# P transposed by VectorE, and PV as 32x64 products: previous keys first, then own keys

**Profiler page.** How to read it: one execution, slowest core, us unless ns; L and a number is a source line. 1 busy time by engine, 2 the same in 40 slices (tenths; PEclk the granted TensorE clock), 3 DMA queues, 4 the chain that set the end, 5 groups by cost and what they waited for, 6 DMA issues and landing times. The chain is left out here.

```text
span 3464.4 us, 162598 instructions
## 1 busy us (share of the span) xinstructions
PE 3295.8 (95%) x64545; PEld 2420.1 (70%) x64545; DVE 2657.1 (77%) x3954; ACT 2427.6 (70%) x4543; POOL 2461.7 (71%) x2109
## 2 busy tenths in 40 slices
PE   4557999999999999999999999999999999999996
PEld 3444777777777777777777777777777777777775
DVE  5656877877878778778778778778778778777784
ACT  3334777777777777777777777777777777777774
POOL 1216777777777777777777777777777777777773
PEclk9778999999999999999999999999999999999998
DMA  3002222223222223222223222223222223222221
GB/s 98 13 5 63 60 65 58 57 66 93 56 64 62 56 61 99 56 58 68 56 58 99 60 58 63 61 58 94 65 58 58 66 58 88 66 61 56 62 64 49
DMA packets 148071, 217.66 MB, mean 63 GB/s; under 512 B 31013, under 2 KB 48563, under 8 KB 148025
## 3 DMA queue, kind: packets, MB, share of 16 engines
q1 hardware_dynamic: 148026, 217.08, 23.4%
HBM read 24.01 MB, written 4.21 MB: 8 GB/s over the span
## 5 line engine op out<-in xcount | busy, mean ns | idle before, releaser
L424 POOL TENSOR_TENSOR rsum<-rsum,rn 128x1024 f32<-128x1024 f32 x384 | 726.8, 1903 | 416.2 <-DVE rn L834 416.1
L416 POOL TENSOR_TENSOR rsum<-prod 128x512 f32<-128x512 f32 x768 | 971.5, 1276 | 40.6 <-DVE prod L811 29.2
L811 DVE TENSOR_TENSOR prod<-gp,tables 128x1024 f32<-128x1024 f32 x768 | 920.0, 1218 | 33.2 <-ACT sq L556 21.8
L1036 PE MATMUL gp<-wqkv,yT 128*128 128x512 f32 x1536 | 799.5, 603 | 2.1 <-DVE prod L811 1.4
L556 ACT ACTIVATE sq<-gp 128x512 f32<-128x512 f32 x768 | 459.8, 599 | 171.0 <-PE gp L1036 146.4
L430 POOL TENSOR_TENSOR pr<-pr,pinv 128x1024 f32<-128x1024 f32 x192 | 365.3, 1903 | 211.1 <-DVE pinv L857 211.1
L564 ACT ACTIVATE qT<-tp 128x512 f32<-128x512 f32 x384 | 229.3, 597 | 394.4 <-PE tp L1046 394.2
L1046 PEld LDWEIGHTS tp<-ident,rsum 128*128 128x128 f32 x3072 | 369.0, 142 | 162.9 <-ACT qT L564 64.7
L1046 PE MATMUL tp<-ident,rsum 128*128 128x128 f32 x3072 | 469.2, 275 | 4.2 <-POOL rsum L424 2.4
L818 DVE TENSOR_REDUCE n<-sq 128x16 f32<-128x1024 f32 x384 | 457.4, 1212 | 11.0 <-ACT sq L556 0.4
L1091 PEld LDWEIGHTS zp<-wo,oT 128*128 128x128 f32 x3072 | 375.4, 193 | 92.9 <-issue 92.3
(11 more groups left out here) (241 smaller groups left out, 5058.8 us busy)
## 6 DMA issues: line engine op xcount, KB each, us to landing
vw<-v SPq DMA_DIRECT2D x1152, 128.0 KB, 2.3
vw<-v SPq DMA_DIRECT2D x576, 64.0 KB, 2.1
wqkv<-in_L_ffn_Wqkv SPq DMA_DIRECT2D x24, 256.0 KB, 4.0
wqkv<-in_L_ffn_Wqkv SPq DMA_DIRECT2D x6, 512.0 KB, 4.4
wo<-in_L_ffn_Wo SPq DMA_DIRECT2D x24, 128.0 KB, 2.9
x<-in_L_attn_x SPq DMA_DIRECT2D x4, 512.0 KB, 8.8
out<-x SPq DMA_DIRECT2D x4, 512.0 KB, 4.4
x<-in_L_ffn_W SPq DMA_DIRECT2D x1, 2046.0 KB
```

Of the source, the lines that this page charges most:

```text
L416: nc.gpsimd.tensor_tensor(rsum[:, c].rearrange("p (h x d) -> p h x d", x=2, d=DH // 2), straight, crossed[:, :, ::-1, :], ALU.add).then_in ...
L424: nc.gpsimd.tensor_tensor(both, both, rn[:, 2 * i * HPC:(2 * i + 2) * HPC, None].to_broadcast([P, 2 * HPC, DH]), ALU.mult).then_inc(rot_do ...
L811: nc.vector.tensor_tensor(prod[:, c % 2].rearrange("p (w h d) -> p w h d", w=2, d=DH), G[c % 2][:, None, :].to_broadcast([P, 2, CH]).rearr ...
L1036: last = mm(G[c % 2], yT[:, s, 0:P], wqkv[:, CHUNK_COL[c]:CHUNK_COL[c] + CH], start=True, stop=True)
```

**Timings so far.**

| | us |
|---|---|
| time, median of 2 (3467.43 to 3469.16) | 3468.3 |
| the profiled execution's own time | 3466.16 |
| its span in the trace | 3464.4 |
| TensorE busy | 3295.8 (95%) |
| VectorE busy | 2657.1 (77%) |
| GpSimd busy | 2461.7 (71%) |
| ScalarE busy | 2427.6 (70%) |

**Reference program.**

```python
def local_attention(q, k, v):
    ...
    bk2, bv2 = (look(bk), look(bv))      # [previous window, own window] on the key axis
    ...
    sim = jnp.einsum('bhwie,bhwje->bhwij', bq, bk2) * QK_SCALE
    sim = jnp.where(mask, -jnp.finfo(sim.dtype).max, sim)
    attn = jax.nn.softmax(sim, -1)
    out = jnp.einsum('bhwij,bhwje->bhwie', attn, bv2)
    return out.reshape(b, h, n, d)
...
for i in range(DEPTH):
    x = attn_layer(shift_tokens(x), Wqkv[i], q_scale[i], k_scale[i], Wo[i]) + x
    x = ffn_layer(shift_tokens(x), ln_g[i], ln_b[i], W1[i], b1[i], W2[i], b2[i]) + x
```

**Modification.**

- VectorE transposes P (`p_turn` now on its queue) in one instruction of 128x1024, which turns each 32x32 block in place. The eight TensorE transposes and ScalarE's copy of P are gone.
- PV runs on 32x64 array tiles: products of 32 keys, first all with the preceding 32 keys (`vp`, V moved by one window), then all with the own 32 keys (`vo`), which add to the first in PSUM. There are 128 fp32 products a tile instead of 64. Each of the four windows writes its own PSUM bank.
- Scores and PV share four PSUM banks (`xp`): scores use the first two, PV all four. The waits follow from that.
- V is copied by DMA to `vo` and `vp` in 5 transfers for a sequence instead of 18.
- The order of the steps in the frames of TensorE, VectorE, ScalarE and GpSimd is another one, and the pipeline is one frame deeper (`AHEAD` 3 instead of 2).

```diff
-AHEAD = 2
+AHEAD = 3
...
-        gp, tp, sp_, po, zp = ps("gp", 2), ps("tp", 1), ps("simp", 2), ps("po", 2), ps("zp", 1)
-        bank = [gp[:, 0], gp[:, 1], tp[:, 0], sp_[:, 0], sp_[:, 1], po[:, 0], po[:, 1], zp[:, 0]]
+        gp, tp, xp, zp = ps("gp", 2), ps("tp", 1), ps("xp", 4), ps("zp", 1)
+        bank = [gp[:, 0], gp[:, 1], tp[:, 0], xp[:, 0], xp[:, 1], xp[:, 2], xp[:, 3], zp[:, 0]]
...
-        G, T, SIM, PO, Z = bank[0:2], bank[2], bank[3:5], bank[5:7], bank[7]
+        G, T, SIM, PV, Z = bank[0:2], bank[2], bank[3:5], bank[3:7], bank[7]
...
             def bands(q, s):
...
-                for ab in range(2):
-                    low, head = ab * DH, slice(ab * CH, (ab + 1) * CH)
-                    for w in range(1, WINS):
-                        sp.dma_start(vw[low:low + BAND, s, w], v[(w - 1) * WIN:(w + 1) * WIN, s, head]).then_inc(vw_in[s], 16)
-                    sp.dma_start(vw[low + WIN:low + BAND, s, 0], v[0:WIN, s, head]).then_inc(vw_in[s], 16)
-                    if s:
-                        sp.dma_start(vw[low:low + WIN, 1, 0], v[P - WIN:P, 0, head]).then_inc(vw_in[1], 16)
+                sp.dma_start(vo[:, s], v[:, s]).then_inc(vw_in[s], 16)
+                sp.dma_start(vp[WIN:P, s], v[0:P - WIN, s]).then_inc(vw_in[s], 16)
+                if s:
+                    sp.dma_start(vp[0:WIN, 1], v[P - WIN:P, 0]).then_inc(vw_in[1], 16)
...
-            def pt_copy(q, s):
-                act.wait_ge(pturn_done, q * 2 + (s + 1 + CR))
-                act.wait_ge(pv_done, q * 2 + (s + CR))
-                nc.scalar.activation(pT[:].rearrange("p (b c) t -> p b (c t)", b=2), po[:], ACT.Copy).then_inc(pt_copied, 1)
-
             def o_copy(q, s):
...
-                nc.scalar.activation(oT[:].rearrange("p (b c) t -> p b (c t)", b=2), po[:], ACT.Copy).then_inc(o_copied, 1)
+                nc.scalar.activation(oT[:].rearrange("p c (w j) -> p w c j", j=WIN),
+                                     xp[:, :, 0:PAIRS * WIN].rearrange("p w (c j) -> p w c j", j=WIN), ACT.Copy).then_inc(o_copied, 1)
...
+            def p_turn(q, s):
+                dve.wait_ge(norm_done, q * 2 + (s + 1 + CR))
+                dve.wait_ge(pv_done, q * 2 + (s + CR))
+                nc.vector.transpose(pT[:].rearrange("p a b -> p (a b)"), pr[:, s].rearrange("p c n -> p (c n)")).then_inc(tr_done, 1)
...
-            def p_turn(q, s):
-                pe.wait_ge(norm_done, q * 2 + (s + 1 + CR))
-                for c in range(PAIRS):
-                    last = nc.tensor.transpose(PO[c // 4][:, c % 4 * P:(c % 4 + 1) * P], pr[:, s, c, :], ident[:])
-                last.then_inc(pturn_done, 1)
-
             def outputs(q, s):
+                tile = q * 2 + s
                 pe.wait_ge(vw_in[s], q * VW_PER_TILE[s] + (VW_PER_TILE[s] + CR))
-                pe.wait_ge(pt_copied, q * 2 + (s + 1 + CR))
+                pe.wait_ge(tr_done, tile + (1 + CR))
                 pe.sem_inc(pv_begun, 1)
-                for c in range(4):
-                    for w in range(WINS):
-                        col = slice(c * P + w * WIN, c * P + (w + 1) * WIN)
-                        for g in range(2):
-                            for ab in range(2):
-                                rows, to, pair = slice(ab * DH, (ab + 1) * DH), (g + ab) % 2 * DH, c + 4 * g
-                                last = mm(PO[ab][to:to + DH, col], vw[rows, s, w, pair * DH:(pair + 1) * DH],
-                                          pT[rows, pair, w * WIN:(w + 1) * WIN], start=True, stop=True, skip_group_check=True)
+                for half, src in enumerate((vp, vo)):
+                    for c in range(PAIRS):
+                        for ab in range(2):
+                            at = ab * CH + c * DH
+                            for w in range(WINS):
+                                rows = slice(w * WIN, (w + 1) * WIN)
+                                last = mm(PV[w][ab * DH:(ab + 1) * DH, c * WIN:(c + 1) * WIN], src[rows, s, at:at + DH],
+                                          pT[rows, 4 * c + 2 * ab + half, :], start=(half == 0 and c == 0), stop=(half == 1 and c == PAIRS - 1), skip_group_check=True)
                 last.then_inc(pv_done, 1)
```

More of the change, by code:

```diff
@@ L29 @@
 KQ = 4
-AHEAD = 2
+AHEAD = 3
 LOADED = 3
-WO_LOADS = 64
+WO_LOADS = 16
 MASKED = -1.0e25
@@ L129, in build @@
         v = sb("v", [P, 2, INNER])
-        vw = sb("vw", [P, 2, WINS, CH])
+        vb = sb("vb", [P, 2, 2, INNER])
+        vo, vp = vb[:, 0], vb[:, 1]
         nmax = sb("nmax", [P, H])
@@ L201, in build @@
             sem(n) for n in ("sims_done", "max_done", "sub_done", "exp_done", "sum_done", "inv_done", "norm_done"))
-        pturn_done, pt_copied, pv_done, o_copied, wo_done, x_upd = (
-            sem(n) for n in ("pturn_done", "pt_copied", "pv_done", "o_copied", "wo_done", "x_upd"))
+        tr_done, pv_done, o_copied, wo_done, x_upd = (
+            sem(n) for n in ("tr_done", "pv_done", "o_copied", "wo_done", "x_upd"))
         w1g_done, w1c_mm, w1c_done, bias_mm, bias_done, vw_zero = (
@@ L451, in frame @@
             def frame(q):
-                ahead, new, one, two = (has(q + 1), has(q), has(q - 1), has(q - 2))
-                if one:
+                new, one, two, three = (has(q), has(q - 1), has(q - 2), has(q - 3))
+                if two:
+                    rotate(q - 2, 1, 0)
+                if new:
+                    load_x(q, 0)
+                if one:
+                    rotary_sum(q - 1, 0, 0)
+                if two:
+                    rotate(q - 2, 1, 1)
+                if one:
+                    rotary_sum(q - 1, 0, 1)
@@ new lines, in frame @@
+                if two:
+                    normalise(q - 2, 0)
+                if one:
+                    rotary_sum(q - 1, 0, 2)
+                    rotary_sum(q - 1, 0, 3)
+                if three:
+                    ffn_rstd(q - 3)
+                if one:
+                    rotate(q - 1, 0, 0)
+                    rotate(q - 1, 0, 1)
+                    rotary_sum(q - 1, 1, 0)
+                    rotary_sum(q - 1, 1, 1)
+                if three:
+                    ffn_residual(q - 3)
@@ L454, in frame @@
+                if two:
+                    normalise(q - 2, 1)
+                if one:
+                    rotary_sum(q - 1, 1, 2)
                     rotary_sum(q - 1, 1, 3)
-                    rotate(q - 1, 1, 0)
-                    rotate(q - 1, 1, 1)
                 if new:
[L458 to L486, removed]
+                    load_x(q, 1)
+                if three:
+                    ffn_gated(q - 3, 0)
+                    ffn_gated(q - 3, 1)
             pool.wait_ge(b1_out, 16 * DEPTH)
-            nc.gpsimd.memset(vw[:, 0, 0, :], 0.0).then_inc(vw_zero, 1)
+            nc.gpsimd.memset(vp[0:WIN, 0], 0.0).then_inc(vw_zero, 1)
@@ L496, in _ @@
         def _(act):
-            for s in (yT_ready, sq_done, ln_done, y0_done, t_copied, v_done, exp_done, pt_copied, o_copied,
+            for s in (yT_ready, sq_done, ln_done, y0_done, t_copied, v_done, exp_done, o_copied,
                       f_yT, f_ss, f_gelu, f_hTc):
@@ L632, in frame @@
             def frame(q):
-                ahead, new, one, two = (has(q + 1), has(q), has(q - 1), has(q - 2))
+                new, one, two, three = (has(q), has(q - 1), has(q - 2), has(q - 3))
+                if one:
+                    square(q - 1, 0, 1)
+                if two:
+                    t_copy(q - 2, 1, 0)
+                    exps(q - 2, 0)
+                if three:
+                    o_copy(q - 3, 1)
+                if one:
+                    square(q - 1, 0, 2)
+                    square(q - 1, 0, 3)
@@ new lines, in frame @@
+                if two:
+                    t_copy(q - 2, 1, 1)
+                    t_copy(q - 2, 1, 2)
+                if three:
+                    ffn_y_copy(q - 3)
+                if one:
+                    guess_log(q - 1, 0)
+                if two:
+                    t_copy(q - 2, 1, 3)
+                if three:
+                    ffn_squares(q - 3)
+                if one:
+                    guess_exp(q - 1, 0)
+                    v_copy(q - 1, 0)
+                    square(q - 1, 1, 0)
+                    t_copy(q - 1, 0, 0)
@@ L634, in frame @@
                 if new:
-                    square(q, 0, 0)
+                    y_copy(q, 0)
                 if one:
-                    exps(q - 1, 0)
-                if new:
-                    square(q, 0, 1)
+                    t_copy(q - 1, 0, 1)
+                    square(q - 1, 1, 1)
+                if two:
+                    exps(q - 2, 1)
                 if one:
-                    t_copy(q - 1, 1, 0)
+                    t_copy(q - 1, 0, 2)
                 if two:
-                    o_copy(q - 2, 1)
@@ L644, in frame @@
-                if new:
-                    square(q, 0, 2)
-                    square(q, 0, 3)
+                    o_copy(q - 2, 0)
                 if one:
```

(288 more changed lines are left out.)

112 lines of the change are left out of this document (8 added, 104 removed).

**Forecast.** The prediction took TensorE to bound the kernel: 3468 us, less 90 us for transposes removed net of costlier PV, plus 12 us for waits and the deeper pipeline's ends, gave 3390 us, range 3290 to 3490 us.

**After the run.** Slower: a run takes 40.5% more time than it did.

The kernel after takes 4871.26 us (median of 2, 4866.82 to 4875.71) against 3468.3 us: a ratio of 1.405, interval 1.402 to 1.409. The change made the kernel 1403 us slower.

The account below looks back on a forecast made before the run.

Parts of the forecast that it names:

- the new cost of the PV products: TensorE, PV: 256 products on eight array tiles take 1.99 to 2.78 us a tile, leaving 169 to 17 us gained.
- worst case: TensorE, PV: 256 products at 15.5 ns take 3.97 us a tile, ending near 3680 us; slower by over 2%: 0.15.
- The pace of PV: TensorE, PV on eight array tiles: 7.8 to 10.9 ns a product, with 2.4 us a tile taken as the estimate.
- 0.47: TensorE, us gained a tile: 0.88 for the removed transposes less 0.41 for more PV, 90 us in all.
- The transpose of P: VectorE: one transpose of 1024 elements takes 1.22 us, adding 235 us and bringing VectorE to about 85% of the span.
- the 12 us: Waits between scores and PV on shared PSUM banks, plus the deeper pipeline's ends: 12 us added.
- TensorE was the bound before: TensorE, middle window: busy all 1000 us, so work removed is worth its full length until VectorE or a new wait takes over.
- The removed transposes: TensorE: the eight transposes of P take 0.88 us for each of 192 tiles, 169 us in all.

**Why the prediction was wrong.**

**The main cause.** The change doubles the PV products, and with them TensorE's loop body grows from 1391 to 1873 instructions, in a count of the built programs. That body no longer stays in the engine's instruction store. Each pass fetches it again: the trace has 860 instruction fetches of 16.4 KB where it had 26, and TensorE stands still in PV, in the scores and at the loop's start, four gaps of 1.3 to 2.8 us in one pass. What shows that this is the cause is one pair of runs: with two of eight score pairs left out, so that the body has 1745 instructions, the kernel after took 3570 us with 38 fetches; with the very same loop moved by 100 instructions that run once before it, it took 4776 us with 857. Apart from these 100 instructions the two differ only in where the loop lies among the blocks of 256 instructions in which it is fetched, and that cost 1206 us: by the count, the loop touches seven blocks in the fast form and eight in the slow one. And the kernel before, which has neither the new tiles nor the new order, took 4892 us instead of 3468 us once its own PV was doubled to give 1903 instructions.

The Trainium skill (Runtime: NRT & Kernel Launch, section Instruction fetch mechanics) says that TensorE's instruction store holds 128 KiB, 2048 instructions, and is refilled in blocks of 16 KiB, 256 instructions. The trace agrees on the block: 14.09 MB in 860 fetches, and breaks 256 instructions apart. On the size the runs leave something open. A body that touches seven blocks was kept, and one that touches eight was fetched again in 9 fetches a pass, as if one block past the loop's end were needed as well. But the kernel before with PV doubled, whose body touches nine blocks by the count, also had some 9 fetches a pass (862 against 26 without the doubling, in 92 repeated passes), so the extra block is not shown. The same section says that the cost of crossing a block is mostly hidden. Here the trace disagrees: a gap inside PV lasted 2.35 us.

**The clock.** The gaps cost more than their length. After a gap of 2.35 us in which TensorE did nothing, the clock was 0.51, the 1.2 GHz level, for the next 3 us, and a chunk took 2.08 us that takes 1.02 us at 2.4 GHz. Over the middle 1000 us the granted clock was 0.86, where the kernel before had 1.00. The fall goes with the gaps: with the shorter loop body it was 1.00 again. It did not come after every gap: after the one of 2.76 us the clock was still 1.00. How the loss divides is an estimate from the waits and the busy time. The gaps are 506 of the 3000 us from 400 to 3400 us, in 63 passes: 8.0 us a pass, some 740 of the 1403 us in the 92 passes of the loop. TensorE's own work took some 39 us a pass (821 of 1000 us busy, 47.6 us a pass) against 32.4 us with the shorter loop body (971 of 1000, 33.4 us a pass), of which the left-out scores are 0.6 us; the other 6 us a pass, some 550 us, fit work at the lower clock.

**The step that failed.** The prediction said that the new cost of the PV products decides, and priced that cost by the array alone, 1.99 to 2.78 us for 256 instructions. It had no term for bringing the instructions to the engine. Its worst case, an unchanged pace of 15.5 ns, came to 3680 us, since it too was only array time. The count of the program and the page before would have asked the question: a loop of some 1400 instructions and 26 instruction fetches in the whole run meant that the loop was being kept, and the change added a third to it.

**The pace of PV.** Eight array tiles were expected to give between 7.8 and 10.9 ns an instruction, and 2.4 us a tile was taken. Unbroken, the group took 2.67 us, 10.4 ns each, close to the pace of the scores on their eight tiles (10.9 ns). So taking the transposes of P off TensorE, 0.88 us, left a gain of 1.99 + 0.88 - 2.67 = 0.20 us a tile instead of 0.47.

**VectorE and the waits.** The transpose of P was priced at 1.22 us by a subtraction of its size and took 1.231 us. VectorE did not become the bound: 875 of 1000 us busy with the short loop. But the 12 us that were charged for new waits and the deeper pipeline were too little. With two of the eight score pairs left out, so that nothing was fetched again in the loop, TensorE was busy for 971 of 1000 us instead of all of them, with a wait in every pass for ScalarE's copy of V, for GpSimd's rotation, and for two VectorE operations. The 0.20 us a tile did not pay for that: with the same two score pairs left out, the kernel before took 3432 us and the kernel after 3570 us. So even with its loop kept, the change was slower, by 4%. Of these 138 us some 94 come in the passes of the loop, 33.37 us each against 32.35 us. The four waits are 0.98 us of such a pass (88 us in 90 passes), where the kernel before with these scores left out had TensorE idle for 6 of 1000 us, 0.2 us a pass; so TensorE's own work did not get shorter either, although PV and the removed transposes together should have made it 0.40 us a pass shorter. Which of its other groups grew stays open. The other 44 us lie in the first and last passes and outside the loop; 25 us in which TensorE waits inside PV for nothing that the profile shows are among them.

**What was right.** TensorE was the bound before. The removed transposes took 0.88 us a tile in the trace of the kernel before, as the prediction said; what their removal alone is worth was not measured.

1206 us for the fetching, with the clock that falls after it, and 138 us for the change itself make 1344 of the 1403 us. The two were measured with some scores left out, so the sum need not close exactly.

**What to carry to other kernels.**

Before a change multiplies small products in a loop, count the instructions of the loop body on that engine, loads included, and look at the page's line of instruction fetches: a few in the whole run (24 to 38 here) mean that the loop is kept, and a number that grows with the passes (some 9 a pass here) means that it isn't. Where TensorE waits for "issue" in the middle of a group of equal products, and the breaks lie a fixed number of instructions apart, the fetch is the suspect, and moving the loop by a few instructions that run once is a cheap test. Near the edge, 128 instructions fewer were worth 1301 us here, 54 us of it their own work. The place counts as well as the length, but moving the loop cannot always help: by the count, seven blocks hold 1792 instructions, so that a body of 1873 touches at least eight wherever it starts.

**What the runs showed of the hardware that was not expected.**

- A kernel whose loop body has 1745 TensorE instructions took 3570 us or 4776 us, depending on 100 instructions ahead of the loop that run once.
- Of some 9 fetches a pass, four showed as gaps in the pass of the kernel after that was read. They came in PV and in the scores, where 256 instructions pass in some 1.3 to 1.4 us (128 products at 10.4 or 10.9 ns), and at the branch back to the loop's start (2.76 us in one pass of the kernel after, 3.61 us in the kernel before with PV doubled).
- PV with 32 keys on eight array tiles took 10.4 ns an instruction, against 15.5 ns with 64 keys on four: twice the instructions took 2.67 us instead of 1.99 us.
